# Thirty-nine turns of the identity on TensorE ahead of the first lookup of an embedding tower

## The edit

Between the wait for the identity and the first lookup, TensorE turns the identity 39 times into the first buffer for turned rows. The result is never read: the first real turn writes over it. In the program the loop's body then stands 77 TensorE instructions later.

```diff
     RAW = 3
+    WARM = 39
 
...
             pe.wait_ge(ident_ok, 1)
+            for _ in range(WARM):
+                pe.transpose(tp[0][:, 0, :], ident[:, :], ident[:, :])
             first_block()
             with pe.Fori(1, S) as s:
                 later_block(s)
```

## The computation

```python
e = jnp.stack([tbl_0[ids[:, 0]], ..., tbl_25[ids[:, 25]]], axis=1)      # 2048 x 26 x 128
sd = jnp.einsum('bfd,bd->bf', e, dense)
ss = jnp.einsum('bfd,bgd->bfg', e, e)
pairs = ss[:, iu, ju]                                                   # upper triangle, 325
z = jnp.concatenate([dense, sd, pairs], axis=1)
h = jnp.concatenate([z, dense], axis=1)                                 # 607 wide
h = jnp.maximum(h @ W_top1 + b_top1, 0.0)                               # 512
h = jnp.maximum(h @ W_top2 + b_top2, 0.0)                               # 256
y = h @ W_top3
```

## Where the time went without the edit

| | before |
|---|---|
| median of 3 runs | 409.64 us (407.13 to 412.58) |
| profiled launch | 408.96 us |
| its span in the trace | 406.8 us |
| TensorE matmul busy | 340.7 us, 84% of the span |
| TensorE weight load busy | 322.0 us, 79% |
| VectorE busy | 262.1 us, 64% |
| GpSimd busy | 252.2 us, 62% |
| ScalarE busy | 104.2 us, 26% |
| mean granted TensorE clock | 0.954 of full speed |

### Profiler output for the unedited kernel

How to read it: one execution, slowest core, us unless ns; L and a number is a source line. 1 busy time by engine, 2 the same in 40 slices (tenths; PEclk the granted TensorE clock), 3 DMA queues, 4 the chain that set the end, 5 groups by cost and what they waited for, 6 DMA issues and landing times.

```text
span 406.8 us, 14123 instructions
## 1 busy us (share of the span) xinstructions
PE 340.7 (84%) x6292; PEld 322.0 (79%) x6292; DVE 262.1 (64%) x501; ACT 104.2 (26%) x212; POOL 252.2 (62%) x267
## 2 busy tenths in 40 slices
PE   0668486998899994998989996799889998599786
PEld 0668385997799883998989985799779987599675
DVE  4999494794569672496739955199548956090212
ACT  3243330232313240122303231123302332032121
POOL 5787777777777777777675777347675777500000
PEclk9998979999999998899899999699999999699899
DMA  7866643344314424234132333114332333100000
GB/s 224 269 205 203 192 130 93 66 105 101 87 52 105 112 56 89 53 104 112 49 90 61 104 84 87 36 53 104 82 86 66 101 87 88 48 2 0 10 5 1
DMA packets 20157, 36.63 MB, mean 90 GB/s; under 512 B 6125, under 2 KB 9069, under 8 KB 20108
## 3 DMA queue, kind: packets, MB, share of 16 engines
q1 hardware_dynamic: 11788, 18.85, 16.8%
q0 software_dynamic: 8320, 17.06, 16.3%
HBM read 35.88 MB, written 0.01 MB: 88 GB/s over the span
## 4 chain that ended last, share of the span: by engine, by line
PE 76%; issue 10%; DVE 7%; ACT 3%; DMA 3%; SPq 0%; DVEq 0%
PE lk L329 18%; PE lk L331 17%; PE gm L364 13%; PE mx L388 11%; PE mx L398 7%; PE tp L342 7%; DVE onehot L562 4%; PE mx L384 3%; DVE table_lo L548 2%; DMA weights<-in_tbl_dram 2%; ACT eT L481 2%; DMA idb<-in_id_columns_dram 1%; PE mx L375 1%; ACT featsT L488 1%; DVE gram_i L567 1%
## 5 line engine op out<-in xcount | busy, mean ns | idle before, releaser
L307 POOL DMA_INDIRECT rows<-in_tbl_dram,ids_sb x260 | 251.5, 967 | 99.5 <-issue 74.7
L562 DVE TENSOR_SCALAR onehot<-idb,row_of 128x513 fp32r<-128x513 int32 x312 | 205.9, 740 | 47.8 <-PE lk L331 43.2
L329 PE MATMUL lk<-onehot,table_hi 128*128 128x256 f32 x624 | 161.5, 297 | 37.3 <-issue 19.2
L331 PE MATMUL lk<-onehot,table_lo 128*128 128x256 f32 x624 | 157.1, 290 | 0.0
L329 PEld LDWEIGHTS lk<-onehot,table_hi 128*128 128x128 f32 x624 | 124.2, 199 | 31.0 <-issue 30.9
L331 PEld LDWEIGHTS lk<-onehot,table_lo 128*128 128x128 f32 x624 | 123.9, 198 | 8.6 <-issue 8.5
L364 PE MATMUL gm<-eT 128*27 128x27 f32 x4096 | 52.4, 194 | 23.0 <-issue 15.7
L470 ACT ACTIVATE eT<-lk 128x512 f32<-128x512 f32 x39 | 26.2, 671 | 177.6 <-PE lk L331 177.6
L364 PEld LDWEIGHTS gm<-eT 128*27 128x27 f32 x4096 | 43.9, 104 | 31.9 <-issue 29.2
L567 DVE STREAM_TRANSPOSE gram_i<-gm 128x864 f32<-128x864 f32 x16 | 17.3, 1083 | 79.5 <-PE gm L364 79.5
L388 PE MATMUL mx<-featsT,weights 117*128 117x128 f32 x384 | 55.3, 281 | 1.0 <-ACT featsT L488 0.3
(11 more groups left out here) (24 smaller groups left out, 76.8 us busy)
## 6 DMA issues: line engine op xcount, KB each, us to landing
idb<-in_id_columns_dram SPq DMA_DIRECT2D x39, 258.0 KB
weights<-in_tbl_dram SPq DMA_DIRECT2D x10, 512.0 KB, 5.6
rows<-in_tbl_dram,ids_sb POOLq DMA_INDIRECT x260, 6.0
dT<-in_r_dense_features_dram SPq DMA_DIRECT2D x16, 64.0 KB
weights<-in_W_top_dram SPq DMA_DIRECT2D x1, 702.0 KB
weights<-in_W_top_dram SPq DMA_DIRECT2D x1, 512.0 KB, 3.9
h1T<-in_W_top_dram SPq DMA_DIRECT2D x1, 256.0 KB, 8.7
weights<-in_W_top_dram SPq DMA_DIRECT2D x1, 256.0 KB, 2.5
```

What stands on the lines that cost most here:

```text
L307: pool.indirect_dma_start(rows[t % T][:, x - NM0, :], None, tables[f], bass.IndirectOffsetOnAxis(ids_sb[:, t, f:f + 1], 0)).then_inc(rows_ ...
L329: pe.matmul(lk[q % 2][:, h, :], table_hi[:, j, c, :], onehot[q % 3][:, c, BS * h:BS * h + BS], start=(c == 0), stop=False)
L331: last_mm = pe.matmul(lk[q % 2][:, h, :], table_lo[:, j, c, :], onehot[q % 3][:, c, BS * h:BS * h + BS], start=False, stop=(c == VC - 1))
L562: dve.tensor_scalar(onehot[q % 3][:, c, 0:IDP * IDW], idb[n % 2][:, :, 0:IDW], row_of[:, c:c + 1], None, ALU.is_equal).then_inc(onehot_ok, 1)
```

## Timing with the edit

The edit saved 7.9% of the run time.

The changed kernel took 374.81 us, the median of 4 runs (373.41 to 377.93), against 408.38 us of the kernel before (405.62 to 412.58, 4 runs). The ratio is 0.921, with a 95% interval from 0.912 to 0.930. The span of the profiled launch fell by 31.0 us, from 406.8 to 375.8 us.

The account below looks back on a forecast made before the run. In the loop TensorE was taken to bound the kernel, partly through issue. The turns gave 0 us, three gaps behind jumps 6 us, the fourth and the clock about 1 us: 402.5 us, 8 times in 10 between 395 and 410.

Parts of the forecast that it names:

- within 2%: Whole kernel: the case of a time within 2% of before, given 0.51, against 0.42 for faster by over 2%.
- the turns are free and their work gains nothing: At the start: 39 turns under 0.25 us each end before the first lookup at 13.07 us; term 0 us.
- "issue" is code loading: Loop steps 1, 3, 5 and 7: 7 lookup waits on issue, 19.2 us, are TensorE loading code.
- the place of the loop decides: Loop: standing 77 instructions later moves the boundary from just behind the head; about 7 us expected of a possible 8.
- the boundary right behind the head makes the second gap: Steps 1, 3, 5, 7: a loaded piece's boundary behind the head costs 1.85 us once, about 2.1 us three times.
- moving it removes the gap: Behind the heads: three gaps after a jump go, 6 us, and about 1 us more from the fourth and the clock.
- the jumps' own gaps stay: At the loop's jumps back: the first gap, 4.09 us at step 3, is the jump itself and stays.
- the gaps in the gram stay: Inside the gram: 10 waits on issue, 15.7 us, set by where boundaries fall, had no gain counted in the forecast.
- The strongest other way: Gram gaps, 15.7 us, grow by half and take back all 7 us and more: 411 us; no own chance given.

## Looking back

### Why the prediction was right in direction and far off in size

The forecast was 402.5 us, between 395 and 410, with "within 2%" somewhat likelier than faster; the changed kernel took 374.8 us.

The main cause: TensorE's code is loaded in pieces (one packet of 16.4 KB each, 256 instructions), and the loop's code, 1621 instructions, lay across 8 of them before the change and lies across 7 after it. Across 8 it was loaded anew at three of the loop's six jumps back, at 11.6 us each (34.9 us less from the head of step 2 to the end, in 3 reloads); across 7 it is loaded once and stays. With the shift of 77 instructions made by already fulfilled waits in place of the turns the kernel took 372.2 us, and with the turns and a shift of 256, the same place within a piece as before, 408.2 us.

Of the 34.9 us, 26.4 are gaps that the profile names "issue", around steps 3, 5 and 7: 11.0 at the jumps to them, 6.3 right behind their heads and 9.1 in the gram. Read the other way, TensorE idles 25.9 us less there and is busy 9.0 us less, most of it in the same three steps, whose granted clock was 0.91 to 0.93.

**That the turns are free and their work gains nothing** was right. They take 0.16 us each and end at 7.88 us, the first lookup starts at 12.63 us, and the loop's first head stands at 67.68 us against 67.16 us. The turns don't help the clock either. The lookups behind them start 0.21 us apart, as before, and how long that pace lasts doesn't follow the turns: 6.1 us before and 2.9 us after, but 3.5 us with the waits in place of the turns, and 6.1 us with the turns and a body made longer by 180 instructions.

**That "issue" is code loading, and that the place of the loop decides** was right. Nothing else was needed: 8 turns in place of 39, a shift of 15 instructions, gave 374.6 us.

**That the boundary right behind the head makes the second gap, and that moving it removes the gap** was right as far as it went. With the loop moved by 200 instructions, which puts the boundary 63 behind the head, one reload was left in the loop, and its gap of 3.82 us had no second one behind it. Before, these second gaps are 1.85, 2.21, 1.89 and 2.20 us, 8.15 us together, of which I counted 6 to 7.

**That the jumps' own gaps stay** was the step that failed: their term in the sum was 0, and it measured 11.0 us. I took the gap of 4.09 us for the price of the jump, and it was the price of a jump to code that was no longer on the core. Its companions before steps 5 and 7 are 3.69 and 3.23 us. After the change six jumps back cost no gap that the profile shows. The trace of before could have told it: steps 2, 4 and 6 have a jump at their head as well and no gap there (from the last layer straight to the lookup at 113.84 us), and the instruction queue moves 9 packets around the jump to step 3 and none in step 2 up to 153 us. I read that alternation as a pattern of places, where it was one of loading and keeping.

**That the gaps in the gram stay** (or grow, in the other way; they are the gram's waits on issue, 15.7 us in all) followed from the same mistake. That boundaries set where they lie was right. Within the loop they fell from 12.2 to 4.4 us, and those 4.4 us are in step 1, the one pass that loads. With them went the low clock: in the reloading steps 3, 5 and 7 the granted clock was 0.91, 0.93 and 0.92, and after the change it is 1.00 from step 2 to the end. One reload, between the heads of steps 2 and 4, shows the parts. Step 2, with the jump's gap in it, falls from 46.50 to 42.21 us, 4.3 us. Step 3 falls from 48.97 to 41.67 us, 7.3 us: 2.2 us of second gap, 2.1 us of gaps in the gram (1.30 and 0.80 us in the chain), and some 3 us left for the clock, which is granted at 0.50, its lower level, from 163.4 to 165.8 us behind the gap, and for smaller gaps.

**The strongest other way**, gram gaps that grow by half to 411 us, did not come: in steps 2 to 7 of the changed kernel the profile's waits show no gap in the gram, and no code is loaded there.

The Trainium skill, "Runtime: NRT & Kernel Launch", section "Instruction fetch mechanics", gives TensorE 128 KiB of instruction memory, 2048 instructions, refilled in blocks of 256. The traces agree: a packet is 16.4 KB, and 8 such pieces with the one that follows don't always stay, while 7 with one do. The same section says that a taken branch whose target lies outside the current window of two pages has to fetch it before execution goes on. The gap of 4.09 us bears out the fetch, but a window of two doesn't fit here: the six jumps back over 7 pieces brought no packet and no gap. The section also calls the cost of crossing a block boundary mostly hidden. Of the body's 7 boundaries in step 1 of before, four show no gap, but three do: 1.85 us right behind the head, where no jump is taken, and 1.6 and 1.5 us inside the gram; the longest in the gram is 2.5 us, in the trace of before and of after.

### What to carry to other kernels

Count what a hardware loop's body has in instructions on its busiest engine, and over how many loaded pieces of code it lies; where it is near the limit (here 1621 instructions across 8 pieces of 256 against 7), a few instructions ahead of the loop, or taken out of it, can be worth 8%. The profile tells it cheaply: packets of the instruction queue in late passes of a loop mean that code is being reloaded, and "issue" gaps at a loop's head that come in some passes and not in others are not the price of a jump. When a gap alternates, compare the good passes with the bad ones before deciding which part of it stays.

### What was not expected

- An already fulfilled wait is dear inside a TensorE program: 80 instructions of two waits each cost 7.0 to 7.5 us at the end of each pass, 0.09 us each, where a pair of weight load and matmul in the gram takes 0.0145 us (256 pairs in 3.7 us).
- 8 pieces are no sharp limit: the code was reloaded at 1, 3 or 6 of the 6 jumps. It was 6 where 180 instructions of fulfilled waits at the end of the body kept TensorE over 7 us in the last piece, and 1 where the loop was moved by 200 instructions and only 22 of the body lay there. That the stay in the last piece decides is argued, not shown by itself.
- The first lookup can be late at little cost: held back from 13.07 to 25.17 us by 179 instructions of fulfilled waits ahead of it, it moved the first head of the loop by 4.8 us only, since VectorE and the tables' loads end later than TensorE there.
